# Projection plan of a head pair without its empty steps

## What was changed

The plan was a list of runs with an empty entry (`None`) behind each group, which left a step without projection units; the rate of units a step was the lowest (in hundredths) at which all fits into 124 steps. The empty entries are gone; the same search now ends at 1.4 units a step in place of 1.6.

```diff
             for phase in range(2):
                 runs += [(two, part, phase, u) for u in range(n_steps(kind))]
 
-        runs.append(None)
-
     def spread(rate):
         plan, at, credit = [[] for _ in range(128)], 0, 0.0
         for n in range(124):
             credit = min(credit + rate, 3.0)
-            if at < len(runs) and runs[at] is None:
-                at += 1
-                continue
-            while at < len(runs) and runs[at] and credit >= 1 and len(plan[n]) < 2:
+            while at < len(runs) and credit >= 1 and len(plan[n]) < 2:
                 if plan[n] and plan[n][-1][:3] != runs[at][:3]:
                     break
                 plan[n].append(runs[at])
                 at += 1
                 credit -= 1
-        return plan, at >= len(runs) - 1
+        return plan, at >= len(runs)
```

## The program it belongs to

```python
xn = _layernorm(x, axis=-1)
Q, K, V = proj(Wq, bq), proj(Wk, bk), proj(Wv, bv)      # x @ W + b, 16 heads of 64
scores = jnp.einsum('bhqd,bhkd->bhqk', Q, K) / jnp.sqrt(jnp.float32(hd))
attn = jax.nn.softmax(scores, axis=-1)
out = jnp.einsum('bhqk,bhkd->bhqd', attn, V)
```

## Baseline

| what | before |
|---|---|
| time, median of 3 runs | 1819.11 us (1818.85 to 1824.96) |
| the profiled execution: its time, its span | 1814.48 us, 1812.9 us |
| cores, spans | 1784.7 to 1812.9 us |
| busy: TensorE, ScalarE, VectorE | 1651.6, 1324.6, 834.4 us |
| chain that ended last: TensorE, issue, ScalarE, VectorE | 85%, 5%, 4%, 2% |
| same place in successive head pairs (ScalarE in the chain) | 341.52, 477.31, 612.90, 748.80 us |
| 250 to 1050 us: TensorE waits for ScalarE, times | 14.6 us, 56 |
| 250 to 1050 us: TensorE waits for VectorE's copies, times | 3.3 us, 15 |

### One profiled run, no edit

How to read it: one execution, slowest core, us unless ns; L and a number is a source line. 1 busy time by engine, 2 the same in 40 slices (tenths; PEclk the granted TensorE clock), 3 DMA queues, 4 the chain that set the end, 5 groups by cost and what they waited for, 6 DMA issues and landing times.

```text
span 1812.9 us, 43431 instructions; the slowest of 8 cores (1784.7 to 1812.9 us)
## 1 busy us (share of the span) xinstructions
PE 1651.6 (91%) x15712; PEld 941.9 (52%) x15712; DVE 834.4 (46%) x1603; ACT 1324.6 (73%) x1510; POOL 328.9 (18%) x417
## 2 busy tenths in 40 slices
PE   3879999999999999999999998879689999999996
PEld 3554554554554554554554553324356666666662
DVE  6652444553443443443443444217523545455645
ACT  4659999999999999999999999985533332332220
POOL 3221000000010000000000000022143444443320
PEclk9799999999999999999999999999889999999998
DMA  9735444454554454454444447844666565665541
GB/s 236 207 67 89 71 77 83 72 87 84 93 100 72 71 88 72 71 86 74 72 71 71 71 83 157 170 73 156 234 226 198 187 214 187 221 208 181 186 150 47
DMA packets 49056, 224.92 MB, mean 124 GB/s; under 512 B 7696, under 2 KB 8336, under 8 KB 46544
## 3 DMA queue, kind: packets, MB, share of 16 engines
q0 software_dynamic: 38336, 186.02, 45.5%
q1 hardware_dynamic: 9936, 35.72, 6.3%
q10 hardware_dynamic: 576, 0.32, 0.1%
HBM read 284.95 MB, written 96.99 MB: 211 GB/s over the span
## 4 chain that ended last, share of the span: by engine, by line
PE 85%; issue 5%; ACT 4%; DVE 2%; DMA 2%; another core or an unknown queue 1%; SPq 0%; DVEq 0%; ACTq 0%; POOL 0%; POOLq 0%
PE accAB L966 24%; PE sc L955 15%; PE zp L746 13%; PE yp L759 12%; PE fb L848 8%; PE fb L853 5%; PE yp L1053 3%; ACT P L1196 3%; PE fb L863 1%; DMA xt<-xseq 1%; DMA xn_scr<-xnf 1%; PE fb L806 1%; PE yp L786 1%; PE fb L813 1%
## 5 line engine op out<-in xcount | busy, mean ns | idle before, releaser
L1196 ACT ACTIVATE P<-sc,tiny 128x1024 bf16<-128x1024 f32 x1024 | 1060.3, 1126 | 25.3 <-PE sc L955 17.5
L966 PE MATMUL accAB<-P,V 64*128 64x512 bf16 x4096 | 627.2, 377 | 10.4 <-remote 4.9
L955 PE MATMUL sc<-QT,KT 64*128 64x512 bf16 x2048 | 403.7, 377 | 54.5 <-ACT P L1196 34.5
L746 PE MATMUL zp<-xeT,w1r 128*128 128x256 bf16 (+6 forms) x2048 | 280.6, 283 | 22.2 <-ACT hT L1102 15.2
L1102 ACT ACTIVATE hT<-zp,b1s 128x256 bf16<-128x256 f32 (+6 forms) x256 | 117.8, 464 | 250.4 <-PE zp L746 209.3
L966 PEld LDWEIGHTS accAB<-P,V 64*128 64x128 bf16 x4096 | 224.7, 93 | 114.1 <-issue 38.2
L955 PEld LDWEIGHTS sc<-QT,KT 64*128 64x128 bf16 x2048 | 123.6, 93 | 279.1 <-issue 249.5
L746 PEld LDWEIGHTS zp<-xeT,w1r 128*128 128x128 bf16 x2048 | 201.4, 99 | 110.5 <-issue 26.5
L759 PE MATMUL yp<-wo,hT 128*128 128x512 bf16 x1024 | 257.6, 379 | 0.0
L658 POOL DMA_DIRECT2D w1bf<-w_c x128 | 63.0, 492 | 878.4 <-ACT P L1196 878.4
L848 PE MATMUL fb<-xnT,wqkv 64*128 64x512 bf16 x1344 | 214.0, 376 | 2.9 <-DVE KT L1344 0.2
(11 more groups left out here) (171 smaller groups left out, 1163.6 us busy)
## 6 DMA issues: line engine op xcount, KB each, us to landing
w1bf<-w_c POOLq DMA_DIRECT2D x128, 512.0 KB, 5.4
xt<-xseq SPq DMA_DIRECT2D x32, 512.0 KB, 7.6
wo2bf<-wo_c POOLq DMA_DIRECT2D x16, 512.0 KB, 5.6
wo<-wo2bf SPq DMA_DIRECT2D x16, 512.0 KB, 5.4
res_scr<-rt SPq DMA_DIRECT2D x16, 512.0 KB, 2.9
xn_scr<-xnf POOLq DMA_DIRECT2D x16, 256.0 KB, 7.6
wqkv<-wq_c POOLq DMA_DIRECT2D x8, 256.0 KB, 6.5
wqkv<-wk_c POOLq DMA_DIRECT2D x8, 256.0 KB, 7.3
```

Source lines behind the costliest of these rows:

```text
L746: ins = te.matmul(zp[z % 2][:, 0:CAPS[e]], w1r[k % 8][:, kc * 256 + (ic % 2) * 128:kc * 256 + (ic % 2 + 1) * 128], xeT[:, lo:lo + CAPS[e]] ...
L955: ins = te.matmul(sc[n % 2][:, h * 512:(h + 1) * 512], KT[g % 2][h * 64:(h + 1) * 64, c * 128:(c + 1) * 128], QT[g % 2][h * 64:(h + 1) * 6 ...
L966: return te.matmul(acc[h][:, :], V[(n // 128) % 2][lo:lo + 64, c * 192 + h * 64:c * 192 + h * 64 + 128], P[n % 6][lo:lo + 64, h * 512:(h + ...
L1196: se.activation(out=P[n % 6][:, :], in_=sc[n % 2][:, :], func=AF.Exp, bias=negm[g % 2][:, :], scale=0.125).then_inc(s_P, 1)
```

## Forecast, written ahead of the run

In the attention loop ScalarE and TensorE were taken as both almost full. Boundary stalls of 52 us, cut to 38 us by recovery, minus 16 us won, gave 22 us more, about 1841 us; 8 in 10 between 1813 and 1868 us.

## Timing with the edit

Change in run time: +5.1%.

| what | before | after |
|---|---|---|
| time, median | 1818.98 us | 1910.29 us (1908.54 to 1918.73, 4 runs) |
| ratio to before | | 1.0507, 95% interval 1.046 to 1.0554 |
| span of the profiled execution | 1812.9 us | 1908.9 us |
| busy ScalarE in the span | 1324.6 us, 73% | 1313.9 us, 69% |
| chain: TensorE, issue, VectorE, ScalarE | 85%, 5%, 2%, 4% | 79%, 9%, 7%, 3% |

A forecast was written before the change was run, and what follows sets the result against it.

The forecast's parts named there:

- The stall of TensorE: At a group boundary without the empty step, TensorE reaches the next group's first matmul early and stalls for about 1.2 us.
- What ScalarE loses at a boundary: ScalarE, with one score tile in reserve, loses 0.5 us at each of 105 boundaries, 52 us if nothing is recovered.
- What is earned back: Lighter steps, mean 0.95 us against ScalarE's 1.04 us, earn back most of a long group's stall; loss put at 38 us.
- What the even spread wins: Over the seven head pairs with projection work, spreading that work better wins at most some 16 us of ScalarE's waits.

## Afterwards

### Why the prediction was wrong in its size

The direction and the mechanism were right: without the empty step, the next group comes to its banks before VectorE has emptied them, TensorE stands, the scores behind it come late, and ScalarE runs dry. This is the main cause of the measured 91 us. ScalarE's gaps at the group boundaries sum to 99 us in the kernel after. With an empty step for each group kept, but moved from behind the group into it, the kernel took 1918.08 us, 1.0563 times the time of before; with the plan of the change but copies of an eighth of the width, so that in six of the seven pairs the banks are free in time at all boundaries but those next to a drain (where VectorE first empties `accAB`), it took 1823.28 us, 1.0024 times. A rate of 1.6 in place of 1.4 with the empty steps gone left it at 1906.14 us.

The Trainium skill, page "PSUM — Partial Sum Buffer", section "PSUM bank collisions raise a hardware error", says that two engines may not be on the same bank and quadrant at once, and that semaphores have to see to it; by that the next group's wait for the copies has to stay. That it takes about 1 us is what the traces here add (83.4 us in 79 waits); no run here dropped the wait.

The prediction was 1841 us, with 1813 to 1868 us as its range; 22 us more were forecast and 91 us came. Its steps:

- **The stall of TensorE.** About 1.2 us was forecast; 1.06 us was measured in the mean (83.4 us in 79 waits). About right.
- **What ScalarE loses at a boundary.** This is the step that failed by most. 0.5 us was forecast, from a score tile in reserve that would last ScalarE 1.9 us from the start of the last scores. At the boundary that the prediction worked out, from the second value group to the norms, the kernel after shows 1.76 us from the start of the last scores to the end of ScalarE's work, 1.96 us to the next scores (2.0 forecast), and 0.49 us from these to ScalarE's start (0.4 forecast), so 0.69 us lost; between two Q groups it is 1.72, 2.10 and 0.49 us, so 0.88 us lost. The reserve was too long in every case, and the trace of before had it: the exponential of the scores that start at 364.49 us begins at 364.98 and takes 1.11 us, so it ends at 366.09 us and not at 366.4. And one boundary stood for all: of the 15 in a pair ten cost 0.80 to 0.94 us, two next to a drain 1.85 and 1.89 us, and the one that was worked out is among the three cheapest. They sum to 14.2 us, 0.95 us each; those of all seven pairs sum to 99 us and not 52, which makes 47 us of the miss.
- **What is earned back.** The prediction said that a long group, at a mean step of 0.95 us against ScalarE's 1.04 us, earns back most of its stall, and cut 52 us to 38. It doesn't. One step behind the boundary between the Q groups the exponential starts 0.65 us after its scores, where it was 0.49 us at the boundary; the lead stays at about that, and ScalarE's own pace, 1.00 us from start to start where it has scores waiting, sets the rest. With the empty steps missing behind the six Q and K groups alone (1840.04 us), each of the six boundaries, ten or eleven steps apart, cost ScalarE 0.86 to 0.97 us, 39 us in seven pairs; some 12 us of that came back in the pace between the gaps. So the 14 us that were taken off for it add to the miss; the pace is counted below.
- **What comes near a drain.** It wasn't in the sum. At four places a pair VectorE drains `accAB` (1.2 us), and copies that fall behind it are later still: TensorE's longest stalls are 2.2 and 2.3 us there, and the boundary one step ahead of a drain costs ScalarE 1.85 and 1.89 us in the pair shown (they are in the sum above). ScalarE's gaps at the drains themselves rose from 14.5 to 23.7 us in the seven pairs, 9 us; about 5 us of it comes from TensorE's clock at half after such a stall (see the last section).
- **What the even spread wins.** 16 us were forecast, from the 13.6 us in 800 us that ScalarE waited. Those waits lay at the drains and stayed. About 12 us came instead from the runs between the gaps: without its gaps a pair takes 131.6 us in place of 133.4. The changed plan has 48 steps of two units a pair, where before had 69, and kept this pace with the short copies and few stalls (130.4 us a pair), while the kernel with the empty steps moved, 64 steps of two units and as many stalls had nearly the pace of before (133.2 us). That points to the plan and not to the stalls; how much of the pace is owed to the spread is not settled, since VectorE had less work with the short copies.

Together, over the seven pairs: 99.0 us at the boundaries and 9.2 us more at the drains, less 12.3 us won in the pace and 2.2 us of other gaps that the kernel before had, is 93.7 us, against 96.0 us between the two spans and 91 us between the medians.

### What to carry to other kernels

An empty step in a plan can be the time that another engine needs to give a buffer back. Before it goes, compare the distance from the last write of a buffer to its next one with the whole way through the other engine, here 1.3 to 1.4 us of copies, 0.1 us before them and 0.1 to 0.3 us from them to the next matmul. Where two engines are both near full and one buffer apart, count each stall that outlasts the reserve in full and as often as it comes: lighter steps later refill the reserve, they don't return the time. A loss that is the difference of two times of 2 us needs each of them to 0.1 us, and the reserve is to be read from the trace, as the time from the start of the last scores to the end of the work on them (here 1.6 to 1.8 us).

### What the runs showed of the hardware that wasn't expected

In the kernel after, the granted clock of TensorE fell to half for about 3 us after a stall of 2.2 us. Windows of 1 us (length; busy time of TensorE, its weight loads, VectorE, ScalarE, GpSimd; granted clock; DMA share; GB/s):

```profile
471.00:472.00 1.00, 0.00 (x0) 0.00 (x0) 1.00 (x3) 0.89 (x1) 0.50 (x1) 1.00 0.00 0
...
473.00:474.00 1.00, 1.00 (x8) 0.48 (x8) 0.88 (x3) 0.25 (x1) 0.00 (x0) 0.54 0.68 131
474.00:475.00 1.00, 1.00 (x8) 0.20 (x3) 0.90 (x2) 0.86 (x1) 0.00 (x0) 0.50 0.00 0
475.00:476.00 1.00, 0.85 (x6) 0.27 (x6) 0.90 (x2) 0.00 (x0) 0.00 (x0) 0.50 0.02 0
476.00:477.00 1.00, 1.00 (x10) 0.46 (x8) 0.72 (x1) 0.10 (x1) 0.00 (x0) 0.75 0.00 0
...
550.00:551.00 1.00, 1.00 (x22) 0.59 (x20) 0.95 (x3) 0.74 (x1) 0.00 (x0) 1.00 0.02 0
```

0.50 is 1.2 of 2.4 GHz. TensorE stood from about 470.6 to 472.81 us, and the eight products with the values that follow took 2.27 us. At the same place two pairs later TensorE stood for 2.20 us, up to 772.05 us, the clock stayed at 1.00, and the eight products took 1.37 us. ScalarE's gap right behind the boundary was 2.04 us in the first case and 0.72 us in the second:

```profile
774.61 11.26 ACT L1191 ACTIVATE P<-sc,tiny 128x1024 bf16<-128x1024 f32 x11 [0.72 <-PE sc L950]
```

So the half clock cost 1.3 us here. In four of the seven pairs that gap is 1.73 to 2.04 us, in the other three 0.72 us: about 5 us of the 91. A stall of 2.31 us that ended at 549.32 us left the clock at 1.00 too, so the length of the stall alone doesn't decide. The Trainium skill, page "TensorE: Matmul & The Clock Gate", Part 1, says that the array's clock has these two levels and falls when the array has been idle; the trace agrees in both levels (1.00 and 0.50).

ScalarE's length of one exponential (1126 and 1130 ns on average) is more than its distance to the next in an unbroken run (11.24 us for 11). In the kernel before, exponentials start at 363.89 and 364.98, 1.09 us apart, behind scores that are 1.09 us apart; in the kernel after they start at 520.25 and 521.25, 1.00 us apart; neither shows a gap. So an engine can be paced by another for some hundredths of a microsecond at each step with no idle time shown.
